# A graph network's second layer: the sources' rows of x gathered a second time, or kept from the first layer

**Trace summary.** The page is one execution under the profiler, slowest core; times in us unless marked ns, Lnnn a source line. Parts: engine busy times, 40 slices in busy tenths (PEclk is TensorE's granted clock), DMA queues, the critical chain, the costliest instruction groups (busy, mean ns, idle before and its releaser), DMA issues. The chain is left out here.

```text
span 2124.4 us, 54081 instructions
## 1 busy us (share of the span) xinstructions
PE 1369.8 (64%) x12556; PEld 1194.4 (56%) x12556; DVE 1793.3 (84%) x5167; ACT 949.0 (45%) x3334; POOL 1327.9 (63%) x1121
## 2 busy tenths in 40 slices
PE   0188878888788888788635555555555555556554
PEld 0177777777777777777624444444444444445443
DVE  3578788878878778878459999999999999999998
ACT  0056556565656555665413333333333333334333
POOL 0256556565566555664267777777777777777764
PEclk9979999999999999999955555555555555555555
DMA  1157677677767677776438877877877877778777
GB/s 47 40 172 222 192 219 212 200 212 203 212 196 216 195 206 207 217 207 199 132 77 237 229 227 223 238 224 219 234 227 222 235 224 229 229 216 238 226 222 216
DMA packets 567714, 430.04 MB, mean 202 GB/s; under 512 B 52936, under 2 KB 529340, under 8 KB 567263
## 3 DMA queue, kind: packets, MB, share of 16 engines
q10 hardware_dynamic: 314736, 283.05, 43.8%
q1 hardware_dynamic: 227566, 105.37, 18.8%
q0 software_dynamic: 25088, 38.79, 7.6%
HBM read 278.87 MB, written 148.13 MB: 201 GB/s over the span
## 5 line engine op out<-in xcount | busy, mean ns | idle before, releaser
L537 POOL DMA_INDIRECT gathered<-in_x,idx x392 | 392.5, 1001 | 364.6 <-DVE idx L563 218.6
L936 POOL DMA_INDIRECT h_src<-h_dram,idx x392 | 419.9, 1071 | 239.6 <-DVE x_src L980 142.5
L1187 PE MATMUL ps_t<-ident,centred 128*96 128x128 f32 x392 | 106.6, 427 | 444.4 <-DVE centred L1044 444.4
L1187 PEld LDWEIGHTS ps_t<-ident,centred 128*96 128x96 f32 x392 | 62.7, 188 | 474.7 <-DVE centred L1044 395.6
L1177 PE MATMUL ps_a<-win,sel 128*64 128x97 f32 x3136 | 299.3, 370 | 20.3 <-DVE sel L1036 20.3
L749 PE MATMUL ps_m<-weights,turned_x 96*128 96x96 f32 x2352 | 289.2, 281 | 0.0
L772 PE MATMUL ps_t<-ident,centred 128*96 128x128 f32 x1176 | 193.0, 302 | 140.9 <-DVE centred L640 125.8
L1177 PEld LDWEIGHTS ps_a<-win,sel 128*64 128x64 f32 x3136 | 243.4, 220 | 69.9 <-issue 69.0
L749 PEld LDWEIGHTS ps_m<-weights,turned_x 96*128 96x128 f32 x2352 | 282.4, 199 | 0.1
L1102 ACT ACTIVATE agg<-ps_a,inv_deg 128x96 f32<-128x96 f32 x784 | 202.3, 340 | 166.6 <-DVE x_own L1050 118.9
L720 ACT ACTIVATE turned_x<-ps_t 96x512 f32<-96x512 f32 x294 | 169.9, 592 | 225.5 <-PE ps_t L772 224.6
(11 more groups left out here) (122 smaller groups left out, 2337.3 us busy)
## 6 DMA issues: line engine op xcount, KB each, us to landing
win<-msg_dram SPq DMA_DIRECT2D x1568, 64.0 KB
msg_dram<-msg ACTq DMA_DIRECT2D x196, 256.0 KB, 4.4
h_dram<-h ACTq DMA_DIRECT2D x98, 388.0 KB, 5.4
h_own<-h_dram ACTq DMA_DIRECT2D x98, 388.0 KB
own<-in_x ACTq DMA_DIRECT2D x97, 384.0 KB
x_own<-in_x ACTq DMA_DIRECT2D x97, 384.0 KB, 4.4
result<-x_own ACTq DMA_DIRECT2D x97, 384.0 KB
xsrc_dram<-gathered ACTq DMA_DIRECT2D x98, 192.0 KB, 3.7
```

The lines of the kernel that those rows point to most:

```text
L537: pool.indirect_dma_start(out=gathered[s.slot][:, c, :], out_offset=None, in_=x, in_offset=bass.IndirectOffsetOnAxis(ap=idx[s.slot][:, c:c ...
L936: pool.indirect_dma_start(out=gathered[s.slot][:, c, :], out_offset=None, in_=h_dram, in_offset=bass.IndirectOffsetOnAxis(ap=idx[s.slot][: ...
```

**Starting point.**

| | before |
|---|---|
| time, median of 3 runs (lowest, highest) | 2116.07 us (2114.67, 2121.76) |
| span of the profiled execution | 2124.4 us |
| VectorE (DVE) busy | 1793.3 us, 84% |
| GpSimd (POOL) busy | 1327.9 us, 63% |
| TensorE (PE) busy | 1369.8 us, 64% |
| ScalarE (ACT) busy | 949.0 us, 45% |
| data moved by DMA | 430.04 MB, mean 202 GB/s |

**Reference program.**

```python
h = jnp.maximum(_layernorm(x, axis=-1), 0.0)
x = x + _L0_gnn_ref(h, edge_index, Wl, bl, Wr, gamma, beta)   # mean of neighbours @ Wl + h @ Wr, batch norm, relu
h = jnp.maximum(_layernorm(x, axis=-1), 0.0)
x = x + _L1_gnn_ref(h, edge_index, W, b)                       # sum of (h[src] @ W + b) by dst, over the degree
```

**Patch.** Layer 1 no longer loads the sources' rows of x from `xsrc_dram`. POOL gathers them from x itself, with the indices that it has for the gather of h: four more indirect DMAs in each step, behind the four of h. The tile for these rows becomes a ring of four in place of two, its semaphores too. Layer 0 no longer stores its gathered rows, and neither the store's issue on ScalarE nor POOL's wait for it is left.

```diff
@@ layer 0, POOL, gather
                             wait(pool, idx_ready, s.n + 1)
                             wait(pool, centred_ready, 2 * s.back(4).n + 1)
-                            wait(pool, xs_stored[s.slot], 16 * s.uses)
                             settle(pool, pool_passed)
@@ layer 0, ScalarE
-                                    wait(act, g_loaded[s.slot], 16 * CH * (s.uses + 1))
-                                    act.dma_start(rows(xsrc_dram, s.n * EDGES, P, CH),
-                                                  gathered[s.slot][:, :, :].rearrange("p c d -> p (c d)")).then_inc(xs_stored[s.slot], 16)
@@ layer 1, tiles
-                xs = [tb(f"x_src{i}", [P, CH, D]) for i in range(2)]
+                xs = [tb(f"x_src{i}", [P, CH, D]) for i in range(4)]
@@ layer 1, POOL, gather
+                            for c in range(CH):
+                                pool.indirect_dma_start(
+                                    out=xs[s.slot][:, c, :], out_offset=None, in_=x,
+                                    in_offset=bass.IndirectOffsetOnAxis(ap=idx[s.slot][:, c:c + 1], axis=0)).then_inc(xs_loaded[s.slot], 16)
@@ layer 1, VectorE
-                                wait(v, xs_loaded[s.par], 16 * (s.half + 1))
-                                v.scalar_tensor_tensor(out=z[:, :, :], in0=z[:, :, :], scalar=0.0, in1=xs[s.par][:, :, :],
+                                wait(v, xs_loaded[s.slot], 16 * CH * (s.uses + 1))
+                                v.scalar_tensor_tensor(out=z[:, :, :], in0=z[:, :, :], scalar=0.0, in1=xs[s.slot][:, :, :],
                                                        op0=ALU.max, op1=ALU.add).then_inc(x2_ready, 1)
@@ layer 1, ScalarE
-                        def load_xs(s):
-
-                            wait(act, x2_ready, 3 * s.back(2).n + 3)
-                            act.dma_start(xs[s.par][:, :, :].rearrange("p c d -> p (c d)"), rows(xsrc_dram, s.n * EDGES, P, CH)
-                                         ).then_inc(xs_loaded[s.par], 16)
...
-                            if s.fixed and s.k == 0:
-                                load_xs(s)
...
-                            if s.back(-1).exists():
-                                load_xs(s.back(-1))
```

More of the change, by code:

```diff
@@ L146, in gnn_kernel @@
     h_dram = nc.dram_tensor("h_dram", [NPAD, D + 1], F32).ap()
-    xsrc_dram = nc.dram_tensor("xsrc_dram", [EPAD, D], F32).ap()
     msg_dram = [nc.dram_tensor(f"msg{i}_dram", [TABLE, MSG], F32).ap() for i in range(2)]
@@ L473, in layer0 @@
                 own_cleared = sem("own_cleared")
-                xs_stored = [sem(f"xs_stored{i}") for i in range(4)]
                 ln_sem = sem("ln_sem")
@@ L733, in _ @@
                             act.wait_ge(msg_stored[k], 16 * len(range(k, STEPS, 4)))
-                            act.wait_ge(xs_stored[k], 16 * len(range(k, STEPS, 4)))
                     @block.tensor
@@ L874, in layer1 @@
                 g_loaded = [sem(f"h_src_loaded{i}") for i in range(4)]
-                xs_loaded = [sem(f"x_src_loaded{i}") for i in range(2)]
+                xs_loaded = [sem(f"x_src_loaded{i}") for i in range(4)]
                 x2_ready = sem("x2_ready")
```

**Predicted.** The prediction took POOL, in place of VectorE, to set layer 1. Its terms, 2116 + 310 lost in layer 1 - 10 gained in layer 0, gave 2416 us; it said 2418 us, range 2360 to 2485.

**After the run.** Change in run time: +15.3%.

The change makes the kernel slower: 2441.7 us (median of 4 runs, 2433.92 to 2446.51) against 2118.61 us before (2114.67 to 2121.76). The ratio is 1.1527, 95% interval 1.1497 to 1.1556.

A forecast was written before the change was run, and what follows sets the result against it.

The forecast's parts named there:

- POOL has 1.8 us of slack, the gathers add 5.0 to 5.3 us, POOL's step becomes 13.6 to 14.1 us: Layer 1: POOL cannot shorten 8.8 us of a 10.6 us step; four added gathers make it set the pace at 13.6 to 14.1.
- VectorE can't pull it back, as its work hangs on POOL's passes behind the gathers: Layer 1: VectorE's pass L995 needs POOL's two passes on h_own, which come after the eight gathers in POOL's order.
- 310 us are lost in layer 1: Layer 1: about 3.0 to 3.5 us lost in each of some 95 steps, 285 to 330 us, entered as 310.
- The gathers may shorten beside an idle VectorE, the lower end of the range: Layer 1: gathers shorten a little with VectorE idle a quarter of the step, giving the lower end of 285 to 330 us.
- VectorE's missing load of x rows gives nothing back: Layer 1: VectorE waits only 2.0 us in all before the pass reading x_src, so dropping the load gains nothing.
- Layer 0 gains 0 to 20 us, put at 10: Layer 0: removing the 192 KB store and its issue on ScalarE, off the path, gains 0 to 20 us.

**Why the prediction came out right, and the term that was too small.**

The main cause is that POOL became the engine that sets layer 1. A step of layer 1 took about 10.6 us before, set by VectorE; the four gathers of x bring POOL's own work per step to 13.93 us, with hardly a wait for another engine left in it. Layer 1 grew from 1056.4 to 1405.8 us. POOL's step and layer 1 in the kernels that were run, from their traces (in the kernel with two gathers, one plain load of consecutive rows of x fills the other half of the tile, so it lacks the edges' rows there):

| kernel | POOL's work per step | layer 1 |
|---|---|---|
| before | 8.8 us, and waits | 1056.4 us |
| with two gathers of x in place of four | 11.34 us | 1152.1 us |
| changed, without POOL's second pass | 13.12 us | 1331.3 us |
| changed, with the second pass on two row groups in place of six | 13.63 us | 1377.2 us |
| changed | 13.93 us | 1405.8 us |

Between any two of the last four, the difference in POOL's step times 90 steps (those with gathers and passes) gives the difference in layer 1 within 3 us where the number of gathers is the same, and within 21 us where it isn't; the rest fits 16 more gathers of 1.25 us in the first eight steps, which have no passes (20 us).

- *POOL has 1.8 us of slack, the gathers add 5.0 to 5.3 us, POOL's step becomes 13.6 to 14.1 us:* right, 13.93 us, though by luck two misses cancel in it. The gaps ahead of the eight gathers were 0.29 us and not 0.24, 0.4 us more in all, and POOL's second pass took 1.50 us and not 1.80, 0.3 us less. Nor do the terms give the lower end: 8.8 and 5.0 us are 13.8 us, and 13.6 needs gathers that shorten. The slack itself is borne out: the first two gathers of x per step cost 95.7 us of layer 1 and the other two 253.7 us, since the first two mostly fill it and the next two cost all of their time.
- *VectorE can't pull it back, as its work hangs on POOL's passes behind the gathers:* the wait was there (432.5 us, ahead of VectorE's own add into h_own, which needs POOL's first pass), but the order isn't its cause. With the x gathers moved behind the passes the kernel took 2430.47 us and VectorE waited 426.5 us. POOL's amount of work decides.
- *310 us are lost in layer 1:* this term was too small; it measured 349 us. It priced some 95 steps at 3.0 to 3.5 us. From POOL's first pass to its last, 97 steps, the two traces differ by 307 us (1121.99 to 2110.22 us before, 1135.54 to 2430.99 us after), within the 285 to 330 us. What it left out is the start: up to its first pass POOL issues the gathers of nine steps, one every 1.25 us, and has almost no slack there, so 36 more gathers are 45 us more work. From the first gather to the first pass POOL took 47.4 us before and 90.1 us after, 43 us more.
- *The gathers may shorten beside an idle VectorE, the lower end of the range:* they didn't, though VectorE was idle for 39% of the stretch and not for a quarter (729.91 of 1200 us busy). The gather of h took 1.075 us before and 1.079 us after, and that of x 1.001 us, as in layer 0.
- *VectorE's missing load of x rows gives nothing back:* nothing speaks against it. Its wait there had been 2.0 us, and POOL's two terms alone (307 and 43 us) make up the 349 us; a kernel without that load alone was not run.
- *Layer 0 gains 0 to 20 us, put at 10:* inside, near the upper end. With layer 0's part made alone (the store and its waits left out, and layer 1 loading consecutive rows of x, not those that the edges want) the kernel took 18 us less (10 to 26). What in layer 0 became shorter was not taken apart.

Put together, 2116 + 349 - 18 = 2447 us, against 2441.7 measured and 2418 predicted.

A plain load cost POOL nothing; a gather of 128 rows holds POOL for 1.25 us from start to start (1717.18 to 1718.43 us). The Trainium skill, "DMA: Bandwidth & Descriptors", section "SWDGE vs HWDGE vs iDMA", says that for DMAs issued from GpSimd a core of that engine computes the descriptors in software, while ScalarE's and SyncE's are emitted by dedicated hardware. The trace agrees on the side of POOL's time; who writes descriptors no run here shows.

**What to carry to other kernels.**

Before a plain DMA is replaced by gathers, count the work that the issuing engine can't shorten, per step, with the gaps between its instructions, and compare it with the step of the engine that sets the pace; count the steps at the start by themselves, where the engine may have no slack. A transfer that saves bytes can still cost time: this change moved 20 MB less (410.38 against 430.04 MB) and lost 15%. And don't price a pass taken off POOL by its length alone, as part of it may come back in the instructions that now run beside VectorE: with POOL's second pass of 1.50 us taken away, its step became only 0.81 us shorter.

**What the hardware showed that was not expected.**

VectorE and POOL held each other up. In the kernel before, VectorE's add of agg into x_own took 2.515 us in the mean in layer 1, where POOL's passes ran beside it; in the changed kernel, where they don't, it took 0.952 us. In its place another pass was held, 1.645 us in place of 0.549, from the groups by line of the changed kernel in layer 1, 1100 to 2300 us:

```profile
L985 DVE TENSOR_TENSOR x_src<-x_src,bn 128x384 f32<-128x384 f32 x86 | 141.5, 1645 | 0.1
...
L1047 DVE TENSOR_TENSOR x_own<-x_own,agg 128x768 f32<-128x768 f32 x83 | 79.0, 952 | 0.0
```

So part of the VectorE time that looked busy before (958.84 of 1000 us) was VectorE being held; by the add of agg alone that is an estimated 147 us, 94 times 1.56 us. The Trainium skill, "SBUF — State Buffer", section "Who interferes with whom", has the rule: "A DVE instruction with two SBUF inputs contends with a GpSimd instruction that reads SBUF". There it calls the port pair that the two engines share an exclusive lock, and says that issue order decides who blocks. The traces agree for the passes of both engines: with POOL's second pass cut to 192 columns, a pass that started 0.04 us behind a VectorE pass over the same tile took 1.16 us and ended 0.44 us after it, against 0.62 us where only passes over 128x4 ran beside it.

The gathers were affected as well. With POOL's second pass removed, gathers that started beside VectorE's large passes took 1.70 us, against 0.94 us beside an idle VectorE. What in a gather is held up was not isolated.
